# Two stages of a decoder kernel joined into one: gated-delta projection and FIR filters

## The chip, the cores and the metric

One core of one Trainium2 chip. The metric is the device time of one execution in microseconds (us). Everything is fp32.

## The reference, cut to what matters

A decoder layer over 32 sequences of 128 tokens, width 256. The change touches the first two steps of its attention part:

```python
q = silu(dwconv(hs @ Wq, conv_q))          # 4-tap causal depthwise convolutions
k = silu(dwconv(hs @ Wk, conv_k))
v = silu(dwconv(hs @ Wv, conv_v))
beta = sigmoid(hs @ Wb)
# per head and chunk of 32 tokens, with normalized k:
attn = where(strict, -(kb @ k.T), 0);  T = inv(I - attn)
# three causal depthwise FIR filters over v: 3, 15 and 64 taps
paths = [dwconv(v, fir_s), dwconv(v, fir_m), dwconv(v, fir_l), delta_path, v]
# the gate reads means and norms of the paths: rows of gW1 for one statistic are summed over 64 channels
```

Then come the delta rule, the gate, an output projection, cross attention and a mixture of experts; none of them is changed.

## The kernel before

The program is a row of stages, each a block in which all engines run their own instruction lists; a stage ends with all engines meeting at a barrier (`signals` clears the semaphores of the stage there). The stages concerned are `build_constants`, `project`, `invert_and_filter`, and then `mix_paths`.

`project` works in blocks of 512 tokens (4 sequences), `NBLK` = 8 of them, written out by `unrolled(count, (step, lag), ...)`: in turn n each engine runs its steps in the listed order, a step with lag l for block n - l. For each block PE makes q, k and v (three pairs of PSUM banks, `projections(p)`, L356), ACT scales the last tap into `conv_acc` (L419), DVE adds three taps (L479), ACT applies silu into `qkv_block` (L437), POOL squares q and k (L545), PE sums the squares and makes beta (`small`, L372 and L375), DVE keeps the sums (L493), POOL takes the power -1/2 (L552), DVE makes the decays (`decays`, L505 to L515). PE turns v (L387) and ACT keeps it in `M.value` (L451). `grams(g)` (L402) makes k k^T for two sequences, `scale_grams(g)` (L527) scales them on DVE into `decay_gram`, and SP stores them: four small DMAs of diagonal blocks to `nd` (L329) and one of 1 MB to `ndg` (L331). q and k are stored too (L320). POOL also reads the gate rows by accumulating DMAs (`gate_rows`, L559), one a turn, and after the last turn folds them in three additions (L571) and a scaling (L576).

`invert_and_filter`: DVE inverts the 32x32 blocks row by row (L701, L707), from `nd`, read back in one DMA of 2 MB (L612), into `inv`, stored at the end (L646). At the same time the filters run over 16 chunks of 16 channels: SP loads four windows of values (`load_window`, L633) and the taps in two halves (`load`, L620 and L622), PE makes 16 fp32 matmuls a chunk (L664, each recorded as two), ACT copies the result from PSUM into `M.filtered` in 12 pieces (`keep`, L677). PSUM has two buffers for this, the windows two, each half of the taps one. POOL blanks taps and windows first (L651, L652).

SP is one queue of DMA issues and waits in program order, and so is each engine's list. Before the change `M.filtered` (96 KB a partition) was allocated after `project` had freed its buffers.

Of the kernel before, what the change touches and what calls it, by code (L numbers as in the profile page):

```python
# [7 lines left out]
B, L, D = 32, 128, 256  # L8
# [6 lines left out]
GH = 512  # L15
# [225 lines left out]
def project(nc, M):  # L241

    NT = 3 * KD
    PB = 4
    with signals(nc) as signal, ExitStack() as ctx:
# [6 lines left out]
        wqkv = sb("wqkv", [128, 3, KD, D])  # L256
# [3 lines left out]
        xT = sb("xT_block", [128, 2, KD, BLK])  # L260
        conv = sb("conv_acc", [128, NT, BLK])
        qkv = sb("qkv_block", [128, 2, NT, BLK])
        squares = sb("qk_squares", [128, 2, 2 * KD, BLK])
# [3 lines left out]
        ndG = sb("decay_gram", [128, 2, BB, H, L])  # L267
        GPART = DV // NBLK
        gsum = sb("gate_rows", [80, GPART, GH])
        psum = ctx.enter_context(nc.psum_tensor("proj_psum", [128, 8, BLK], fp32))  # L270
        V_BANK, S_BANK, G_BANK = PB, PB + 1, PB + 2

# [24 lines left out]
        sel_set = sem("sel_set")  # L297
        block = ctx.enter_context(nc.Block())
# [8 lines left out]
        def _(sp):  # L307
# [25 lines left out]

            for i, w in enumerate((M.wq_dram, M.wk_dram, M.wv_dram)):
                sp.dma_start(wqkv[:, i, :, :], w.rearrange("(k p) n -> p k n", p=128)).then_inc(weights_in, 16)
# [3 lines left out]
            unrolled(NBLK, (store_qk, 3), (load_x, 0), (store_decays, 3))  # L339
            for u in range(2):  # L340
                sp.wait_ge(qk_stored[u], 32 * (NBLK // 2))
                sp.wait_ge(nd_stored[u], 16 * (NC + 1) * (NBLK // 2))

        @block.tensor
        def _(pe):
            def projections(p):
                def step(n):
# [6 lines left out]
                    for m in (2 * p, 2 * p + 1):  # L354
                        for k in range(KD):
                            mm = pe.matmul(psum[:, pair_bank(n, p, m % 2), :],  # L356
                                           wqkv[:, m // KD, k, (m % KD) * 128:(m % KD) * 128 + 128],
# [34 lines left out]
            def grams(g):  # L392
                def step(n):
# [3 lines left out]
                    for q in (2 * g, 2 * g + 1):  # L397
# [10 lines left out]
            unrolled(NBLK, (projections(0), 0), (grams(0), 2), (small, 1), (projections(1), 0), (grams(1), 2),  # L408
                     (turn_values(0), 1), (projections(2), 0), (turn_values(1), 1))

# [48 lines left out]

        @block.vector  # L460
        def _(dve):
# [3 lines left out]
            dve.memset(headsel[DV:128, 1:2], 1.0).then_inc(sel_set, 1)  # L465
            dve.wait_ge(weights_in, 7 * 16)
# [69 lines left out]

        @block.gpsimd
        def _(pool):
# [23 lines left out]
            pool.memset(gsum[:, :, :], 0.0).then_inc(gate_step, 1)  # L562
            pool.wait_ge(gate_step, 1)
            unrolled(NBLK, (gate_rows, 0), (square(0), 0), (square(1), 0), (inverse_norms, 0))


            pool.wait_ge(gate_in, 16 * NBLK)
            done = 1
            for half in (4, 2, 1):
# [3 lines left out]
                done += 1  # L573
            pool.wait_ge(gate_step, done)

            pool.tensor_scalar(M.gw1s[:, :], gsum[:, 0, :], M.stat_scale[:, 0:1], None, ALU.mult)  # L576


def invert_and_filter(nc, M):

    NFIR = len(FIRS)
    with signals(nc) as signal, ExitStack() as ctx:
        def sb(name, shape):
            return ctx.enter_context(nc.sbuf_tensor(name, shape, fp32))

        def sem(name):
            return signal(name)

        nd = sb("neg_decay_blocks", [128, NC, CB, CB])
        inv = sb("inverses", [128, NC, CB, CB])  # L590
        prod = sb("products", [128, 2, 2, (CB - 1) * (CB - 1)])
        toep = sb("toep", [REACH, 2, NFIR, QUART, TC])
        window = sb("window", [REACH, 2, NQ, B, FC])
        psum = ctx.enter_context(nc.psum_tensor("fir_psum", [128, 2, FC, NQ * B], fp32))
        SHORT = HALF - 16
        PIECES = NFIR * NQ

        nd_in = sem("nd_in")
        inv_row = [sem(f"inv_row{g}") for g in range(2)]
        inv_mul = [sem(f"inv_mul{g}") for g in range(2)]  # L600
        inv_set = sem("inv_set")
# [1942 lines left out]
```

## Time and profile before

| | us |
|---|---|
| median of 3 runs | 1626.49 (1619.87 to 1629.96) |
| the profiled execution | 1622.4 |
| its span | 1620.7 |
| PE busy, of the span | 1445.0 (89%) |
| DVE busy | 883.0 (54%) |
| ACT busy | 673.8 (42%) |
| POOL busy | 527.6 (33%) |
| mean granted clock of TensorE, of full speed | 0.89 |

The profile is of one execution. Busy time says how full an engine is over all stages; what a change in one stage is worth is read from that stage's own timeline. Times of rows are in us from the start of the span. PE's weight loads are a row of their own (PEld), SPq is SP's queue of DMA issues. "idle before" is time of the engine just before an instruction, and the arrow names what released it.

### The profile page before, as it was taken

To read this page: it belongs to the slowest core of one execution; us is meant where nothing else is said; L and a number is where in the kernel's file an instruction comes from. 1 tells how busy PE (TensorE), PEld (TensorE's weight loads), DVE (VectorE), ACT (ScalarE), POOL (GpSimd) and SP (SyncE) were. 2 spreads that over 40 slices of the span, in tenths; PEclk is the share of its full clock that TensorE was granted. 3 is DMA by queue.
4 is the path that set the end of the run, shared out by engine and by line. 5 is a ranking of instruction groups with operands and counts; after the bars stand their busy time and mean duration, and the time that the engine had idled before them with its cause. 6 is when DMAs were issued, how large, how long until landed. Compare 5 with 4: busy or idle time off the path is not lost. (4 is left out here: it accounts for less than half of the span.)

```text
span 1620.7 us, 25729 instructions
## 1 busy us (share of the span) xinstructions
PE 1445.0 (89%) x8444; PEld 1130.5 (70%) x8445; DVE 883.0 (54%) x1708; ACT 673.8 (42%) x1269; POOL 527.6 (33%) x460
## 2 busy tenths in 40 slices
PE   4999948995999999938999999997979999999995
PEld 1666638995888888727888888884656666666643
DVE  3567649944899999944434444445612212212186
ACT  3333306995777777722333333341112222222214
POOL 2443540001455555533222221120314444444311
PEclk9778755557999999968999999997989999999998
DMA  3477555454333333204222211114011111111164
GB/s 86 99 194 194 138 197 143 125 153 128 97 102 95 91 91 91 59 25 142 69 95 76 67 59 60 43 40 146 14 52 56 56 58 55 56 57 55 49 201 136
DMA packets 149355, 151.89 MB, mean 94 GB/s; under 512 B 63936, under 2 KB 115744, under 8 KB 147744
## 3 DMA queue, kind: packets, MB, share of 16 engines
q1 hardware_dynamic: 136352, 117.34, 23.9%
q0 software_dynamic: 8320, 29.37, 6.9%
q10 hardware_dynamic: 4608, 4.20, 0.7%
q8 instruction: 45, 0.74, 0.2%
q14 instruction: 30, 0.25, 0.0%
HBM read 98.43 MB, written 42.99 MB: 87 GB/s over the span
## 5 line engine op out<-in xcount | busy, mean ns | idle before, releaser
L2368 DVE TENSOR_TENSOR hidden<-unit_psum,gate 128x352 f32<-128x352 f32 x72 | 37.8, 525 | 210.6 <-ACT gate L2331 210.6
L1781 POOL TENSOR_TENSOR scores<-scores,score_max 128x1024 f32<-128x1024 f32 x32 | 60.7, 1897 | 247.9 <-DVE score_max L1709 247.9
L664 PE MATMUL fir_psum<-window,toep 96*96 96x128 f32 x512 | 116.6, 401 | 23.1 <-DMA toep<-in_fir 20.6
L677 ACT ACTIVATE filtered<-fir_psum 32x512 f32 (+1 forms) x192 | 112.7, 587 | 45.6 <-PE fir_psum L664 40.9
L664 PEld LDWEIGHTS fir_psum<-window,toep 96*96 96x96 f32 x512 | 111.6, 257 | 28.0 <-DMA window<-value 20.3
L479 DVE SCALAR_TENSOR_TENSOR conv_acc<-proj_psum,conv_taps,conv_acc 128x508 f32<-128x508 f32 (+1 forms) x144 | 95.5, 733 | 60.4 <-ACT conv_acc L419 60.4
L356 PE MATMUL proj_psum<-xT_block,wqkv 128*128 128x512 f32 x192 | 107.2, 712 | 23.5 <-DMA xT_block<-in_xT 21.1
L2299 PE MATMUL unit_psum<-wd,hiddenT 128*128 (+1 forms) x432 | 112.0, 395 | 13.6 <-issue 12.5
L2230 POOL DMA_INDIRECT unit_rows<-x_rows,token_of_slot x72 | 69.9, 970 | 127.4 <-PE unit_psum L2273 104.9
L2237 POOL DMA_INDIRECT outs<-unit_out,choice_of_slot x72 | 71.1, 987 | 99.2 <-DVE unit_out L2373 96.5
L2299 PEld LDWEIGHTS unit_psum<-wd,hiddenT 128*128 128x128 f32 (+1 forms) x432 | 76.4, 190 | 36.4 <-issue 28.5
L2282 PE MATMUL unit_psum<-wg,rowsT 128*128 x288 | 98.5, 465 | 0.6 <-ACT rowsT L2325 0.6
L2282 PE MATMUL unit_psum<-wu,rowsT 128*128 x288 | 98.1, 463 | 0.0
L356 PEld LDWEIGHTS proj_psum<-xT_block,wqkv 128*128 128x128 f32 x192 | 42.5, 233 | 71.8 <-issue 71.8
L2331 ACT ACTIVATE gate<-unit_psum 128x352 f32<-128x352 f32 x72 | 33.4, 463 | 132.1 <-PE unit_psum L2282 132.1
L1126 DVE TENSOR_REDUCE path_stats<-filtered 128x12 f32 (+1 forms) x64 | 60.3, 942 | 35.3 <-PEq L127 35.3
L2282 PEld LDWEIGHTS unit_psum<-wu,rowsT 128*128 128x128 f32 x288 | 55.3, 192 | 31.1 <-issue 1.0
L904 PEld LDWEIGHTS mix_psum<-beta_r_v_to_solution,solver_blocks 128*32 128x32 f32 x1024 | 59.3, 110 | 21.9 <-issue 16.0
L2337 ACT ACTIVATE hiddenT<-unit_psum 128x256 f32<-128x256 f32 x72 | 27.6, 383 | 112.0 <-PE unit_psum L2290 112.0
L904 PE MATMUL mix_psum<-beta_r_v_to_solution,solver_blocks 128*32 128x64 f32 x1024 | 69.6, 221 | 1.4 <-ACT beta_r_v_to_solution L1020 1.4
L552 POOL TENSOR_TENSOR qk_ssq<-qk_ssq,minus_half 128x32 f32<-128x32 f32 x8 | 43.5, 5438 | 80.3 <-DVE qk_ssq L493 80.3
L2373 DVE COPY unit_out<-unit_psum 128x256 f32<-128x256 f32 x72 | 30.6, 424 | 67.1 <-PE unit_psum L2299 67.1
(283 smaller groups left out, 3291.1 us busy)
## 6 DMA issues: line engine op xcount, KB each, us to landing
gate_rows<-in_gw1s POOLq DMA_DIRECT2D x8, 1280.0 KB, 9.8
ndg<-decay_gram SPq DMA_DIRECT2D x8, 1024.0 KB, 5.3
neg_decay_gram<-ndg SPq DMA_DIRECT2D x16, 512.0 KB, 3.6
ctxT_tiles<-in_ctxT SPq DMA_DIRECT2D x16, 512.0 KB, 3.5
gathered<-outs SPq DMA_DIRECT2D x32, 256.0 KB, 2.7
window<-value SPq DMA_DIRECT2D x32, 192.0 KB, 2.9
toep<-in_fir SPq DMA_DIRECT2D x64, 96.0 KB, 2.1
xT_block<-in_xT SPq DMA_DIRECT2D x8, 512.0 KB, 3.7
```

The source lines that it names most:

```text
L356: mm = pe.matmul(psum[:, pair_bank(n, p, m % 2), :], wqkv[:, m // KD, k, (m % KD) * 128:(m % KD) * 128 + 128], xT[:, u, k, :], start=(k == ...
L479: ins = dve.scalar_tensor_tensor(out=acc[:, :, s:L], in0=raw[:, :, 0:L - s], scalar=taps[:, c // KD, c % KD, TAPS - 1 - s:TAPS - s], in1=a ...
L552: pool.tensor_tensor(ssq[:, u, :, :], ssq[:, u, :, :], wide(wide(M.minus_half[:, 0], [128, 2 * H], 1), [128, BB, 2 * H], 1), ALU.pow).then ...
L664: mm = pe.matmul(psum[0:NFIR * QUART, u, TC * w + c, :], toep[:, w, :, :, c].rearrange("p f t -> p (f t)"), window[:, u, :, :, TC * w + c] ...
L677: act.activation(M.filtered[q * QUART:(q + 1) * QUART, f, bass.ds(n, 1), :, :].rearrange("p k b c -> p (k b) c"), psum[f * QUART:(f + 1) * ...
L904: mm = pe.matmul(psum[rows, SOLVE, at:at + DV], solver[:, u, t, h, rows], xs[:, u, at:at + DV], start=True, stop=True)
L1126: dve.tensor_reduce(stat[:, u, t, 0:12, s], fir, AX.XY, ALU.add, apply_absolute_value=mag)
L1781: pool.tensor_tensor(sc[:, i % 2, t, :, :], sc[:, i % 2, t, :, :], wide(mx[:, t, :], [128, XH, L], 2), ALU.subtract).then_inc(shifted[t], 1)
L2230: pool.indirect_dma_start(out=rows[:, u, :], out_offset=None, in_=M.x2_dram[:, :], in_offset=bass.IndirectOffsetOnAxis(ap=M.token_of[:, n: ...
L2237: pool.indirect_dma_start(out=M.outs_dram[:, :], out_offset=bass.IndirectOffsetOnAxis(ap=M.choice_of[:, n:n + 1], axis=0), in_=done[:, u, ...
L2282: mm = pe.matmul(psum[:, u, bank, 0:EH], rowsT[:, u, k, :], w[:, bass.ds(chosen["gate_up"], 1), k, :].rearrange("p e n -> p (e n)"), start ...
L2299: mm = pe.matmul(psum[:, u, DOWN, 0:D], hidT[0:HR[t], u, t, :], M.wd[0:HR[t], bass.ds(chosen["down"], 1), t, :].rearrange("p e n -> p (e n)"),
```

## The change

`project` and `invert_and_filter` become one stage, `project_and_filter`, with no barrier between. `M.filtered` is allocated before it, and the large projection buffers are views into parts of it that the filters fill late: `keep` of chunks 0 and 1 writes free memory, chunks 2 and 3 write over the weights, the first rows of the convolutions; later chunks over q, k, v, the grams, the squares and x. The filters' PSUM is that of the projection: chunk 0 uses banks 0 to 3 (projection pairs), chunk 1 banks 4 to 7 (values, sums, grams). The last half block of grams is made after chunk 0 of the filters. The read of the decay blocks is split in 7/8 and 1/8. The gate rows are read two a turn in the first turns and folded in turns 4 and 5 on POOL; they share memory with the decay blocks read back.

```diff
+        def unfiltered(f, first, last):
+            return M.filtered[:, f, first:last, :, :].rearrange("p k b c -> p (k b c)")
+        qkv = unfiltered(0, 4, 16).rearrange("p (u t n) -> p u t n", u=2, t=NT)
+        conv = unfiltered(1, 2, 8).rearrange("p (t n) -> p t n", t=NT)
+        ndG = unfiltered(1, 8, 16).rearrange("p (u q h t) -> p u q h t", u=2, q=BB, h=H)
+        squares = unfiltered(2, 8, 16).rearrange("p (u t n) -> p u t n", u=2, t=2 * KD)
+        xT = unfiltered(2, 4, 8).rearrange("p (u k n) -> p u k n", u=2, k=KD)
+        wqkv = [unfiltered(*at).rearrange("p (k n) -> p k n", k=KD) for at in ((0, 2, 3), (0, 3, 4), (2, 2, 3))]
+        nd = sb("neg_decay_blocks", [128, NC, CB, CB])
+        gsum = nd[0:80, :, :, :].rearrange("p c i j -> p (c i j)").rearrange("p (g n) -> p g n", n=GH)
+        fir_psum = psum[:, :, :].rearrange("p (u b) (c n) -> p u (b c) n", u=2, n=NQ * B)
 # SP
-            unrolled(NBLK, (store_qk, 3), (load_x, 0), (store_decays, 3))
+            for n in range(NBLK + 2):
+                if n >= 3:
+                    store_qk(n - 3)
+                if n < NBLK:
+                    load_x(n)
+                if n == NBLK - 1:
+                    sp.wait_ge(blank, 2)
+                    load(0, 0)
+                if n >= 3:
+                    store_decays(n - 3)
+            for g in range(2):
+                sp.wait_ge(v_kept[g], NBLK)
+            load_window(0, 0)
+            load_window(0, 1)
+            store_qk(NBLK - 1)
+            load(0, 1)
+            sp.wait_ge(gate_step, 5)
+            held = 4 * BB * (NBLK - 1)
+            blocks = M.nd_dram.rearrange("b h (c i) j -> (b h) c i j", i=CB)
+            for u in range(2):
+                sp.wait_ge(nd_stored[u], 16 * (NC + 1) * ((NBLK - u) // 2))
+            sp.dma_start(nd[0:held, :, :, :], blocks[0:held]).then_inc(nd_in, 16)
+            store_decays(NBLK - 1)
+            for u in range(2):
+                sp.wait_ge(nd_stored[u], 16 * (NC + 1) * (NBLK // 2))
+            sp.dma_start(nd[held:128, :, :, :], blocks[held:128]).then_inc(nd_in, 16)
+            with sp.Fori(1, NFC // 2) as j:
+                for u in range(2):
+                    load_window(j, u)
+                    load(j, u)
 # PE, after the turns (the last grams(1) left out of them)
+            for p in range(PAIRS):
+                pe.wait_ge(conv_done[p], NBLK)
+            filters(0, 0)
+            grams(1)(NBLK - 1)
+            pe.wait_ge(ssq_kept, NBLK)
+            for g in range(2):
+                pe.wait_ge(v_kept[g], NBLK)
+                pe.wait_ge(gram_scaled[g], NBLK)
+            filters(0, 1)
+            with pe.Fori(1, NFC // 2) as j:
+                filters(j, 0)
+                filters(j, 1)
 # ACT, after the turns
+            keep(0, 0)
+            keep(0, 1)
+            act.wait_ge(small_mm, NBLK)
 ...
+            keep(1, 0)
+            keep(1, 1)
+            for u in range(2):
+                act.wait_ge(qk_stored[u], 32 * (NBLK // 2))
+                act.wait_ge(nd_stored[u], 16 * (NC + 1) * (NBLK // 2))
+            with act.Fori(2, NFC // 2) as j:
+                keep(j, 0)
+                keep(j, 1)
 # DVE: the identity blocks of inv are set at the start; after the turns
-            dve.wait_ge(nd_in, 16)
+            dve.wait_ge(nd_in, 32)
 # POOL
+            gate_rows(0)
+            pool.memset(toep[:, :, :, :, :], 0.0).then_inc(blank, 1)
+            pool.memset(window[:, :, :, :, :], 0.0).then_inc(blank, 1)
+            for n in range(NBLK):
+                if 1 <= n <= 4:
+                    gate_rows((2, 4, 6, 7)[n - 1])
+                square(0)(n)
+                square(1)(n)
+                if n <= 2:
+                    gate_rows(2 * n + 1)
+                inverse_norms(n)
+                if n == 4:
+                    pool.wait_ge(gate_in, 16 * NBLK)
+                    sum_gate_rows(4, 1)
+                if n == 5:
+                    sum_gate_rows(2, 2)
+                    sum_gate_rows(1, 3)
+                    pool.wait_ge(gate_step, 4)
+                    pool.tensor_scalar(M.gw1s[:, :], gsum[:, 0, :], M.stat_scale[:, 0:1], None, ALU.mult).then_inc(gate_step, 1)
```

`sum_gate_rows(half, done)` waits for the step before and adds the upper half of the gate rows to the lower, as the loop after the turns did.

## Rows read from the trace of the kernel before

**Rows 1.** Windows by stage: busy us of each engine (instructions), clock, DMA share, GB/s.
```profile
core 0: us, PE busy (x) PEld busy (x) DVE busy (x) ACT busy (x) POOL busy (x), PEclk, DMA share, GB/s
14.00:200.00 186.00, 175.98 (x776) 111.23 (x777) 118.59 (x202) 61.65 (x91) 78.09 (x32) 0.83 0.59 150
...
217.00:237.00 20.00, 3.25 (x28) 2.69 (x26) 9.57 (x9) 0.00 (x0) 10.07 (x6) 0.50 0.51 174
...
248.00:376.00 128.00, 116.64 (x512) 111.60 (x512) 92.70 (x103) 112.70 (x192) 0.14 (x1) 0.50 0.45 131
```
**Rows 2.** Timeline, 216 to 232 us, all engines: start, us, engine, line, instruction, idle before.
```profile
216.20 0.60 ACT L451 ACTIVATE value<-proj_psum 128x512 f32<-128x512 f32 x1 [1.27 <-PE proj_psum L387]
216.63 0.49 SPq L331 DMA_DIRECT2D ndg<-decay_gram  x1
...
217.17 8.29 POOL L571 TENSOR_TENSOR gate_rows<-gate_rows 80x2048 f32<-80x2048 f32 x3
217.28 4.41 DVE L505 TENSOR_SCALAR tanh_beta<-tanh_beta 128x16 f32<-128x16 f32 x1 [2.70 <-issue]
...
225.57 1.57 POOL L576 TENSOR_SCALAR gw1s<-gate_rows,stat_scale 80x512 f32<-80x512 f32 x1
...
225.87 2.08 PE L402 MATMUL proj_psum<-qkv_block 64*128 64x128 f32 x16 [7.70 <-DVE decay_gram L527]
227.99 1.29 DVE L527 TENSOR_TENSOR decay_gram<-proj_psum,neg_decay 128x512 f32<-128x512 f32 x2 [2.27 <-PE proj_psum L402]
229.35 1.93 SPq L329 DMA_DIRECT2D nd<-decay_gram  x4
231.32 0.49 SPq L331 DMA_DIRECT2D ndg<-decay_gram  x1
```
**Rows 3.** Timeline, 241 to 271 us, all engines.
```profile
241.67 2.53 SPq L633 DMA_DIRECT2D window<-value  x4
...
248.01 14.35 PE L664 MATMUL fir_psum<-window,toep 96*96 96x128 f32 x64 [20.06 <-DMA toep<-in_fir]
...
262.92 14.68 PE L664 MATMUL fir_psum<-window,toep 96*96 96x128 f32 x64 [0.56 <-DMA toep<-in_fir]
...
270.38 14.65 ACT L677 ACTIVATE filtered<-fir_psum 32x512 f32 x24 [0.39 <-PE fir_psum L664]
```
**Rows 4.** DMA issues in short windows: KB each, us from issue to landing.
```profile
ndg<-decay_gram SPq DMA_DIRECT2D x1, 1024.0 KB, 4.3
...
neg_decay_blocks<-nd SPq DMA_DIRECT2D x1, 2048.0 KB, 8.4
...
window<-value SPq DMA_DIRECT2D x2, 192.0 KB, 3.5
...
toep<-in_fir SPq DMA_DIRECT2D x4, 96.0 KB, 2.7
...
kT<-qkv_block SPq DMA_DIRECT2D x1, 512.0 KB, 7.3
...
gate_rows<-in_gw1s POOLq DMA_DIRECT2D x8, 1280.0 KB, 9.8
```
**Rows 5.** Timeline, end of the filter stage: DVE, SP, ACT.
```profile
336.40 4.21 DVE L707 TENSOR_REDUCE inverses<-products 128x62 f32<-128x1922 f32 x2
...
361.15 0.38 SPq L646 DMA_DIRECT2D inv<-inverses  x1
...
367.80 7.31 ACT L677 ACTIVATE filtered<-fir_psum 32x512 f32 x12 [0.37 <-PE fir_psum L664]
```
**Rows 6.** Timeline, a projection turn, 163 to 180 us: PE and POOL.
```profile
163.67 6.20 PE L356 MATMUL proj_psum<-xT_block,wqkv 128*128 128x512 f32 x8
...
164.33 5.43 POOL L552 TENSOR_TENSOR qk_ssq<-qk_ssq,minus_half 128x32 f32<-128x32 f32 x1 [10.69 <-DVE qk_ssq L493]
...
171.38 3.60 PE L356 MATMUL proj_psum<-xT_block,wqkv 128*128 128x512 f32 x8
...
173.22 1.88 POOL L545 TENSOR_TENSOR qk_squares<-qkv_block 128x1024 f32<-128x1024 f32 x1 [2.44 <-ACT qkv_block L437]
...
175.79 1.89 POOL L545 TENSOR_TENSOR qk_squares<-qkv_block 128x1024 f32<-128x1024 f32 x1 [0.69 <-ACT qkv_block L437]
...
179.88 1.05 PE L372 MATMUL proj_psum<-headsel,qk_squares 128*128 128x2 f32 x8
```

More of the change, by code:

```diff
@@ L297, in project @@
         sel_set = sem("sel_set")
+        nd_in = sem("nd_in")
+        inv_row = [sem(f"inv_row{g}") for g in range(2)]
+        inv_mul = [sem(f"inv_mul{g}") for g in range(2)]
+        inv_set = sem("inv_set")
+        inv_stored = sem("inv_stored")
+        blank = sem("window_blank")
+        toep_in = [sem(f"toep_in{w}") for w in range(2)]
+        window_in = [sem(f"window_in{u}") for u in range(2)]
+        half_done = [sem(f"fir_half_done{w}") for w in range(2)]
+        fir_kept = [sem(f"fir_kept{u}") for u in range(2)]
         block = ctx.enter_context(nc.Block())
@@ L407, in _, with grams_but_last, filters @@
             pe.wait_ge(sel_set, 1)
-            unrolled(NBLK, (projections(0), 0), (grams(0), 2), (small, 1), (projections(1), 0), (grams(1), 2),
+            def grams_but_last(n):
+                if n < NBLK - 1:
+                    grams(1)(n)
+            unrolled(NBLK, (projections(0), 0), (grams(0), 2), (small, 1), (projections(1), 0), (grams_but_last, 2),
                      (turn_values(0), 1), (projections(2), 0), (turn_values(1), 1))
+            def filters(j, u):
+                n = 2 * j + u
+                pe.wait_ge(window_in[u], 16 * NQ * (j + 1))
+                pe.wait_ge(fir_kept[u], PIECES * j)
+                for w in range(2):
+                    pe.wait_ge(toep_in[w], 32 * (n + 1))
+                    for c in range(TC):
+                        mm = pe.matmul(fir_psum[0:NFIR * QUART, u, TC * w + c, :], toep[:, w, :, :, c].rearrange("p f t -> p (f t)"),
+                                       window[:, u, :, :, TC * w + c].rearrange("p q b -> p (q b)"), start=True, stop=True)
+                    mm.then_inc(half_done[w], 1)
+            for p in range(PAIRS):
[3 more added lines that the diff above has]
+            pe.wait_ge(ssq_kept, NBLK)
+            for g in range(2):
+                pe.wait_ge(v_kept[g], NBLK)
[4 more added lines that the diff above has]
+                filters(j, 1)
         @block.scalar
@@ L465, in _ @@
             dve.memset(headsel[DV:128, 1:2], 1.0).then_inc(sel_set, 1)
+            dve.memset(inv[:, :, :, :], 0.0).then_inc(inv_set, 1)
+            dve.wait_ge(inv_set, 1)
+            for c in range(NC):
+                ins = dve.memset(inv[:, c, :, :].rearrange("p k i -> p (k i)")[:, 0:CB * CB:CB + 1], 1.0)
+            ins.then_inc(inv_set, 1)
+            dve.wait_ge(inv_set, 2)
             dve.wait_ge(weights_in, 7 * 16)
@@ L560, in gate_rows, with sum_gate_rows @@
                                max_dma_last_dim=8192).then_inc(gate_in, 16)
[L562 to L569, printed above, removed]
+            def sum_gate_rows(half, done):
                 pool.wait_ge(gate_step, done)
@@ L651, in _ @@
+            pool.memset(gsum[:, :, :], 0.0).then_inc(gate_step, 1)
+            pool.wait_ge(gate_step, 1)
+            gate_rows(0)
             pool.memset(toep[:, :, :, :, :], 0.0).then_inc(blank, 1)
             pool.memset(window[:, :, :, :, :], 0.0).then_inc(blank, 1)
[L654 to L668 removed]
```

186 lines of the change are left out of this document (61 added, 125 removed).

## The prediction

> **What bounds the kernel now.** I read the windows by stretch first, then the timeline at the seam of the two stages, then the landings of the DMAs there. The windows [rows 1] cut the first 420 us by stage: the projection keeps PE busy 176 of 186 us; from 217 to 237 PE is busy 3.25 us in 20 and ACT not at all; from 248 to 376 PE and ACT are both nearly full (116.6 and 112.7 of 128). So PE bounds the projection, nothing bounds the seam, and PE and ACT hold each other in the filter stage. The reader is to see in the timeline [rows 2] why the seam is empty. The last values are kept at 216.8, which is all that a filter window needs. After that come the decays: DVE's small scaling takes 4.41 us beside POOL's gate sum, the last grams run on PE at 225.87, DVE scales them until 229.3, SP issues four small stores and a 1 MB one (231.32). That store lands 4.3 us later [rows 4], at 235.6; then come the barrier, the read of the decay blocks, a wait for POOL to blank the tiles, four windows from 241.67, and the first filter matmul at 248.01 [rows 3]. From there ACT and PE run in step: two chunks take PE 14.68 us with its waits and ACT's last copy ends at 367.80 + 7.31 = 375.1 [rows 5], and the stage with it. DVE's inversion ended at 336.4 + 4.2 = 340.6 and is not the limit. What starts the filters earlier is therefore worth its full time, as long as the rest of the stage keeps its pace of about 7.49 us a chunk (chunk 2 at 270.38 to the end at 375.1 on ACT is 104.7 us for 14 chunks) [rows 3, 5].
>
> **The projection turns.** Buffers only move, so PE, ACT and DVE have the same instructions. POOL changes. Removed at the end: three gate sums and a scaling, 8.29 + 1.57 us from 217.17 [rows 2]. They were beside the last decays, which start no filter any more. Added to turns 4 and 5: the first sum, about 4.5 us of the 8.29 (DVE's one scaling stood 4.41 us behind it), then 3.8 + 1.6 = 5.4 us. Before the squares POOL has 3.5 us (norms end at 164.33 + 5.43 = 169.8, the first square starts at 173.22; 2.44 of it is idle, the rest a gate issue) [rows 6]; so the squares come 1.0 and 1.9 us late. In the turn shown the second square ended at 177.7 and PE read it at 179.88 [rows 6]: 1.9 us of need against 2.2 us of cover, so I count zero, and 0 to 2 us if the cover is gone. Gate reads go out twice a turn in turns 0 to 2, each waiting for the landing of the one before, ahead of the inverse norms; a gate read lands in 9.8 us (median) [rows 4], a turn's norms and squares fill most of that, and POOL stood 10.7 us idle ahead of the norms [rows 6]: zero. The blanking of the tiles on POOL and the identity blocks on DVE go to the start, before the first convolutions: zero. SP gets four filter loads in turn 7, about 2 us of issue, ahead of the stores of block 4, for which it then waits on DVE anyway: zero.
>
> First the row, then a page: DVE's scaling of 128x16 numbers took 4.41 us, from just after POOL's sum began to just as its first piece ended [rows 2]. The Trainium skill, "SBUF — State Buffer", section "Who interferes with whom", says that VectorE's two-port modes and GpSimd share a port pair under an exclusive lock, held for a whole instruction; this trace agrees. By that rule sums in mid-turn can hold DVE's decays by up to 4.5 us; by the order of the rows they end before the decays start or push them by 1 to 1.5 us, in front of a convolution that has later cover. The sum stands.
>
> **The first window.** SP has issued the store of block 6 by 217.1 (216.63 + 0.49) and the values are kept at 216.8. Four window DMAs take 2.53 us to issue [rows 3]; the last starts at 219.1 and lands 3.5 us later: 222.6 [rows 4]. They stand behind the 1 MB store issued at 216.63, which lands at 221, so I take 223.2. Late bound: the slowest landing of a store in a busy stretch, 7.3 us, gives 226.4. The filter taps are there since turn 7. Chunk 0 takes half of 14.35 us [rows 3], 7.2, to F = 230.4.
>
> **The new wait.** PE then does the last grams, 2.1 us, and DVE the scaling, 1.3 us [rows 2]: with hand-overs F + 3.5 = 233.9. Only then SP can store block 7, and SP is one queue: the taps of chunk 1 (second half waits for F, two issues, 1.0 us), the read of 7/8 of the decay blocks at F + 1.1, the stores of block 7 (1.97 us, then the 1 MB store at F + 5.5), a wait for that store to land, the read of the last eighth (0.35), and only behind it the windows and taps of chunk 2. Who waits for that is PE. The store alone would land 4.3 us after issue, F + 9.8. Queued behind the 7/8 read, which lands at F + 1.1 + 8.4 x 7/8 = F + 8.5, it needs up to 1 MB at that read's pace, 4.2 us: F + 12.7 [rows 4]. I take F + 11.7, near the late end, since the store is issued 3 us before the read has landed: 242.1. Then 0.4 for the last read, 2.53 for four windows, 0.6 to the second tap issue, and its landing of 2.7 us: chunk 2 starts on PE at 248.3. PE is done with chunk 1 at 233.9 + 7.2 = 241.1 and idles 7 us. ACT's copies of chunk 1 end at 248.5, so ACT idles too until 255.5.
>
> **The rest.** In the kernel before chunk 2 started at 262.92 [rows 3]. From there the two programs do the same in the same order, so the shift is 262.9 - 248.3 = **14.6 us**. It arrives at the end of the stage if nothing else is late. The inversion starts when the last blocks are in, about 245.5, as before, and ends at 340.7. The store of the inverses was issued at 361.15 behind the last taps; 14.6 earlier is 346.6, landing about 6 to 8 us later, by 355. ACT ends at 360.5. Both have about 6 us in hand. ACT waits for the stores of q, k and the decays before it writes over them in chunk 4 (about 270 on ACT, landed by 242): nothing. One barrier less is inside the 14.6, not beside it.
>
> The sum: profiled execution 1622.4 (its span is 1620.7) - 14.6 = 1607.8. That execution lies 4.1 below the median of 1626.49, so against the median: **1611.9**. Bounds of the two unknown landings: early (222.6, F + 9.8) saves 2.5 more, gain 17.1; late (226.4, F + 12.7) costs 4.2, gain 10.4. So 1609.4 to 1616.1 before the spread of the runs (1619.87 to 1629.96).
>
> **Rival A, PE's clock returns.** The granted clock is 0.50 from 217 to 376, 1.2 GHz, though PE is busy 91% of the filter stage [rows 1]. With the 30 us hole gone it might be granted 2.4 GHz in the filters. Then chunk 0 and chunk 2 each end 3.6 us earlier, and ACT alone sets the pace, 7.31 instead of 7.49 over 13 chunks, 2.3 us: gain 24.1, 1602.4. Against it: 128 us of dense filters never raised it. The Trainium skill, "TensorE: Matmul & The Clock Gate", section "What's actually happening", says sustained activity releases the throttle; by that rule the rival would be the outcome, and the row of this stage speaks against it. Chance 0.06.
>
> **Rival B, slower.** POOL's late squares (turns 4 to 6) leave PE waiting before the small matmuls, and PE comes back at the low clock for the rest of the projection. Eight projection matmuls take 6.20 us at the low clock and 3.60 at the high one [rows 6]; two of three such groups in a turn are fast now, so a turn costs 5.2 us more. It decides from three turns on (14.6 / 5.2 = 2.8); all five from turn 4 give 26.0 - 14.6 = +11.4: 1637.9. For it: the cover is only 2.2 us and the added sums use 1.9 of it. Against it: in the turn shown the low-clock group (163.67) is followed by a high-clock one (171.38), so a dip is made good within the turn. Chance 0.06.
>
> **Rival C, the hole only moves.** SP's queue blocks on the 1 MB store so long that chunk 2 starts no earlier than before: that needs the store to land 14.6 us later than I say, at F + 26. No landing in the rows is over 8.4 us. If so: 1626.5. Chance 0.05.
>
> **How the numbers follow.** My forecast, gain 10.4 to 17.1, has 0.83. A measurement of this kernel can tell about 1%, 16.3 us, from no change; so 14.6 (0.9%) sits just inside. Over 1% faster: rival A, and 0.30 of the forecast, its early end with the spread of runs, together 0.36. Within 1%: the rest of the forecast and C, 0.58. Slower by over 1%: 0.06 for the part of B and unforeseen contention beyond its price. The range 1603 to 1620 takes in both bounds and the spread of the runs, and A nearly; B and C lie outside.
>
> **What the profile after would show.** Right: first filter matmul about 223, DVE's last gram scaling about 232.5 to 234, PE idle some 7 us before chunk 2 with taps or windows as releaser, that chunk at 246 to 252, stage end near 360, clock 0.50 throughout, small matmuls of turns 5 and 6 without a wait for squares. Wrong: a first filter matmul after 227, a PE gap of 10 us or more at chunk 2, projection turns longer than before, a stage end set by the inverses' store rather than ACT, or a granted clock of 1 in the filters.

## The result and the profile after

Twenty executions of each kernel: the kernel before 1623.77 us in the median (1619.87 to 1629.96), the changed one 1621.25 (1609.98 to 1622.97). The ratio of the means (1624.24 and 1618.70) is 0.9966, 95% interval 0.9953 to 0.9980: 5.5 us faster, 3.2 to 7.6. The medians alone differ by 2.5 us, because the executions of the changed kernel lie in two groups, twelve from 1620.5 to 1623.0 and eight from 1610.0 to 1617.3. The prediction was 1611.9, in a range from 1603 to 1620. The direction was right, the size was not. The forecast was subtracted from 1626.49, the median of three executions; from the 1623.77 of twenty the same gain would give 1609.2. The profiled execution after took 1622.37 us, its span is 1620.6, and the one before had 1622.4 and 1620.7: these two profiles show no difference in sum, and have to be read stage by stage.

The seam on the timeline after, all engines, whole lines (start, us, engine, line, instruction, idle before). Views into `M.filtered` carry its name, and all PSUM carries the name `proj_psum`; L477 are the grams, L498 the filters, L569 their copies.

```profile
220.29 0.60 ACT L555 ACTIVATE value<-proj_psum 128x512 f32<-128x512 f32 x1 [1.27 <-PE proj_psum L462]
220.73 0.51 SPq L351 DMA_DIRECT2D ndg<-filtered  x1
221.34 6.35 SPq L372 DMA_DIRECT2D window<-value  x8
221.36 0.17 DVE L644 TENSOR_SCALAR tanh_beta<-tanh_beta 128x16 f32<-128x16 f32 x1 [2.68 <-issue]
...
228.29 7.30 PE L498 MATMUL proj_psum<-window,toep 96*96 96x128 f32 x32 [6.03 <-DMA window<-value]
...
235.52 1.88 PE L477 MATMUL proj_psum<-filtered 64*128 64x128 f32 x16
...
236.51 0.35 SPq L402 DMA_DIRECT2D neg_decay_blocks<-nd  x1
237.45 1.29 DVE L666 TENSOR_TENSOR filtered<-proj_psum,neg_decay 128x512 f32<-128x512 f32 x2 [13.85 <-PE proj_psum L477]
238.82 4.84 SPq L349 DMA_DIRECT2D nd<-filtered  x4
...
239.24 7.30 PE L498 MATMUL proj_psum<-window,toep 96*96 96x128 f32 x32 [1.84 <-DVE filtered L666]
243.70 3.49 SPq L351 DMA_DIRECT2D ndg<-filtered  x1
...
251.42 0.31 SPq L406 DMA_DIRECT2D neg_decay_blocks<-nd  x1
252.06 2.52 SPq L372 DMA_DIRECT2D window<-value  x4
...
258.05 4.26 PE L498 MATMUL proj_psum<-window,toep 96*96 96x128 f32 x18 [11.51 <-DMA toep<-in_fir]
...
362.88 7.31 ACT L569 ACTIVATE filtered<-proj_psum 32x512 f32 x12 [0.37 <-PE proj_psum L498]
```

Five things are to be seen against [rows 2, 3, 5]. The last values are kept at 220.9 instead of 216.8, by the same instructions. From there to the first filter matmul it is 7.4 us instead of 31.2, so the old hole is gone. DVE's small scaling takes 0.17 us instead of 4.41, since POOL adds nothing beside it. But a new hole of 11.5 us stands ahead of chunk 2, and SP's lines show what comes before it: the four small stores take 4.84 us to issue instead of 1.93, the 1 MB store 3.49 instead of 0.49, and SP then waits for the landing until 251.42. And ACT ends at 370.2 instead of 375.1: of 14.6 us forecast, 4.9 arrive at the end of the stage.

Two windows of 3 us in that place (columns as in [rows 1]) show the DMA engines nearly full (the share is the last but one number):

```profile
239.00:242.00 3.00, 2.76 (x13) 2.79 (x14) 0.00 (x0) 2.88 (x6) 0.00 (x0) 0.75 0.98 268
242.00:245.00 3.00, 3.00 (x15) 3.00 (x15) 0.00 (x0) 0.91 (x2) 0.00 (x0) 0.50 0.97 219
```

The 4.9 us then vanish. The path mixing takes the same in both (350.3 us from barrier to barrier after, 350.5 before). The cross attention does not. Its window, from barrier to barrier, first of the kernel before, then of the changed kernel:

```profile
725.89:1105.96 380.07, 358.41 (x2496) 317.24 (x2496) 165.18 (x353) 130.03 (x224) 90.68 (x64) 0.94 0.23 73
```
```profile
720.92:1105.94 385.02, 364.37 (x2496) 321.74 (x2496) 164.06 (x353) 130.13 (x224) 90.65 (x64) 0.92 0.23 72
```

The same 2496 matmuls keep PE busy 6 us longer at a mean granted clock of 0.92 instead of 0.94. The clock column of the whole trace has 60.7 us of that stage at 1.2 GHz, and 49.0 before. Eight projection matmuls take 6.20 us at the low clock and 3.60 at the high one [rows 6]; by that, an estimate, 42% of each us at the low clock is lost, and 11.7 us more of it cost 4.9 us, which is all of the difference.

### The profile page after: what moved, and what is told of

Its sections match the earlier page's. It is cut to its first block and busy times, and to the rows that moved or that the text cites. A ratio compares the mean times of both kernels' runs of the same rounds, so it can differ in the third digit from the quotient of the medians.

```text
span 1620.6 us, 25691 instructions
## 1 busy us (share of the span) xinstructions
PE 1453.7 (90%) x8444; PEld 1138.4 (70%) x8445; DVE 878.0 (54%) x1708; ACT 673.9 (42%) x1269; POOL 527.5 (33%) x460
## 5 line engine op out<-in xcount | busy, mean ns | idle before, releaser
L1818 POOL TENSOR_TENSOR scores<-scores,score_max 128x1024 f32<-128x1024 f32 x32 | 60.7, 1896 | 247.9 <-DVE score_max L1746 247.9
L498 PE MATMUL proj_psum<-window,toep 96*96 96x128 f32 x512 | 116.7, 401 | 22.0 <-DMA toep<-in_fir 11.5
L498 PEld LDWEIGHTS proj_psum<-window,toep 96*96 96x96 f32 x512 | 111.6, 256 | 26.9 <-DMA toep<-in_fir 15.6
L431 PE MATMUL proj_psum<-filtered 128*128 128x512 f32 x192 | 106.1, 705 | 24.4 <-DMA filtered<-in_xT 22.0
L569 ACT ACTIVATE filtered<-proj_psum 32x512 f32 (+1 forms) x192 | 112.7, 587 | 36.6 <-PE proj_psum L498 32.1
L618 DVE SCALAR_TENSOR_TENSOR filtered<-proj_psum,conv_taps,filtered 128x508 f32<-128x508 f32 (+1 forms) x144 | 95.5, 734 | 56.3 <-ACT filtered L523 56.3
L431 PEld LDWEIGHTS proj_psum<-filtered 128*128 128x128 f32 x192 | 42.1, 231 | 72.5 <-issue 72.5
```

What stands on the lines that cost most here:

```text
L431: mm = pe.matmul(psum[:, pair_bank(n, p, m % 2), :], wqkv[m // KD][:, k, (m % KD) * 128:(m % KD) * 128 + 128], xT[:, u, k, :], start=(k == ...
L498: mm = pe.matmul(fir_psum[0:NFIR * QUART, u, TC * w + c, :], toep[:, w, :, :, c].rearrange("p f t -> p (f t)"), window[:, u, :, :, TC * w ...
L569: act.activation(M.filtered[q * QUART:(q + 1) * QUART, f, bass.ds(n, 1), :, :].rearrange("p k b c -> p (k b) c"), fir_psum[f * QUART:(f + ...
L618: ins = dve.scalar_tensor_tensor(out=acc[:, :, s:L], in0=raw[:, :, 0:L - s], scalar=taps[:, c // KD, c % KD, TAPS - 1 - s:TAPS - s], in1=a ...
L1818: pool.tensor_tensor(sc[:, i % 2, t, :, :], sc[:, i % 2, t, :, :], wide(mx[:, t, :], [128, XH, L], 2), ALU.subtract).then_inc(shifted[t], 1)
```

## Experiments

Absolute times compare badly from profile to profile, so the table counts from one event that all kernels share: K, the end of the last copy of values. "End" is the barrier that closes the filter stage. us, one profile each, and the ratio to the kernel before where it was timed.

| kernel | K | chunk 0 starts | chunk 2 starts, from K | end, from K | ratio (interval) |
|---|---|---|---|---|---|
| before | 216.8 | 248.0 | 46.1 | 158.6 | |
| e11 before again | 220.0 | 251.0 | 46.2 | 158.8 | |
| e4 before, new gate schedule | 220.1 | 245.3 | 40.0 | 152.7 | 0.9986 (0.9971 to 1.0002) |
| changed | 220.9 | 228.3 | 37.2 | 149.7 | 0.9966 (0.9953 to 0.9980) |
| e8 changed again | 213.9 | 221.1 | 36.7 | 149.3 | 0.9949 (0.9934 to 0.9963) |
| e7 only grams first | 220.3 | 227.3 | 37.5 | 150.1 | 0.9957 (0.9941 to 0.9973) |
| e10 read whole, behind the stores | 213.2 | 221.0 | 37.5 | 150.2 | 0.9975 (0.9963 to 0.9986) |
| e1 bulk read early | 218.4 | 225.8 | 35.0 | 147.6 | 0.9955 (0.9938 to 0.9972) |
| e2 windows first | 217.0 | 224.5 | 29.5 | 142.5 | 0.9931 (0.9911 to 0.9951) |
| e3 grams first, queue reordered | 214.9 | 222.2 | 28.7 | 141.2 | 0.9922 (0.9905 to 0.9939) |
| e5 read last | 213.7 | 221.4 | 25.2 | 143.4 | 0.9916 (0.9893 to 0.9938) |
| e9 read in quarters | 220.2 | 227.4 | 24.9 | 140.5 | 0.9914 (0.9898 to 0.9931) |

Equal kernels agree within 0.5 us in the last two columns of times, although K itself moves by 7 us. The profiles with pauses (e6, e12, e13 and e14 below), whose pause comes after this stage, have 36.8, 37.0 and 37.0 us to chunk 2 for the changed kernel and 46.0 for the kernel before. So the change is worth 158.7 - 149.5 = 9.2 us at the end of this stage.

**e1: the bulk read early.** SP's read of 7/8 of the decay blocks moves ahead of the wait for chunk 0.

```diff
             store_qk(NBLK - 1)
-            load(0, 1)
             ... (the read of blocks[0:held])
+            load(0, 1)
             store_decays(NBLK - 1)
```

> The 7/8 read of the decay blocks goes out before the wait for chunk 0's first half, about 7 us earlier. In the changed kernel the four small stores of block 7 took SP 4.84 us to issue and the 1 MB store 3.49 us (1.93 and 0.49 in the kernel before), and SP was free at 251.4. Theory A (the stores are held up by the read in front of them on SP's queue of the DMA engines): both issues return to about 2 and 0.5 us, SP is free some 4 us earlier, chunk 2 starts about 254 instead of 258.05, the filter stage ends about 366 instead of 370.2. Theory B (the stores are slow to issue for another reason, such as their new place in memory): issues stay at 4.8 and 3.5 us and chunk 2 starts within 1 us of 258.

SP's queue in its profile:

```profile
236.50 2.55 SPq L349 DMA_DIRECT2D nd<-filtered  x4
239.09 1.38 SPq L351 DMA_DIRECT2D ndg<-filtered  x1
246.19 0.31 SPq L406 DMA_DIRECT2D neg_decay_blocks<-nd  x1
```

Issue falls from 8.3 to 3.9 us, though not quite to the 2.5 of theory A: that theory, in the main. The stage ended at 366.0, as expected, but half of that is an earlier K; from K the move is worth 2 us and not 4, because the early read now stands behind the windows and the q and k stores, and the taps of chunk 1 behind it: chunk 1 began 14.8 us after chunk 0 instead of 10.9.

**e2: windows and taps of chunk 2 ahead of the wait for the stores**, besides e1's order.

```diff
+            load_window(1, 0)
             store_decays(NBLK - 1)
+            load(1, 0)
             ... (wait for the stores, read of the last eighth)
+            load_window(1, 1)
+            load(1, 1)
```

> As the early bulk read, and besides the windows and taps of chunk 2 are issued before the wait for block 7's stores, the last eighth of the decay blocks is read behind them. Theory A (PE's gap ahead of chunk 2 is SP's queue standing in that wait): PE starts chunk 2 within 1 us of the end of chunk 1, at about 247 instead of 258, the stage ends at about 359 and the inversion, whose start stays near 252, ends at about 347. Theory B (transfers or ACT's copies hold chunk 2 anyway): chunk 2 starts after 252 and the stage ends after 364.

PE in its profile: one piece from chunk 1 on, with no gap ahead of chunk 2.

```profile
239.09 14.72 PE L502 MATMUL proj_psum<-window,toep 96*96 96x128 f32 x64 [5.25 <-DMA toep<-in_fir]
```

Chunk 2 starts at 246.5, right behind chunk 1, and the stage ends at 359.5: theory A, both times as expected. Against e1 it is 5.1 us more from K. The new hole was SP standing in a wait with chunk 2's loads behind it.

**e3: the last grams ahead of chunk 0** on PE, block 7's decays stored ahead of the taps of chunk 1, chunk 2's windows ahead of the wait, one read of 2 MB.

```diff
 # PE
-            filters(0, 0)
             grams(1)(NBLK - 1)
+            filters(0, 0)
 # SP, after store_qk(NBLK - 1)
+            store_decays(NBLK - 1)
+            load(0, 1)
+            load_window(1, 0)
             ... (wait for the stores; the two reads of parts of blocks are taken out)
+            sp.dma_start(nd[:, :, :, :], blocks).then_inc(nd_in, 16)
+            load(1, 0)
+            load_window(1, 1)
+            load(1, 1)
```

> The last grams run before chunk 0 of the filters, where PE waits for windows anyway; block 7's decays are stored before the taps of chunk 1, the windows of chunk 2 go ahead of the wait for those stores, and the decay blocks are read back in one DMA. If the new wait was the whole of the shortfall beyond the projection, chunk 0 starts at about 228 to 229, chunks follow without a gap, chunk 2 starts at about 243 and the stage ends at about 355, 15 us earlier than in the changed kernel; the median is then about 20 us below the kernel before, ratio 0.987. If the stores in front of the windows' traffic delay chunk 0 by 3 us or more, or the early chunks are then limited by taps, the stage ends later than 360.

```profile
222.15 7.33 PE L498 MATMUL proj_psum<-window,toep 96*96 96x128 f32 x32 [3.20 <-DMA window<-value]
233.24 7.30 PE L498 MATMUL proj_psum<-window,toep 96*96 96x128 f32 x32 [3.76 <-DMA toep<-in_fir]
243.56 14.35 PE L498 MATMUL proj_psum<-window,toep 96*96 96x128 f32 x64 [3.02 <-DMA toep<-in_fir]
```
```profile
222.99 4.07 SPq L349 DMA_DIRECT2D nd<-filtered  x4
227.10 0.49 SPq L351 DMA_DIRECT2D ndg<-filtered  x1
```

Chunk 2 starts at 243.6 and the stage ends at 356.1, near the 243 and 355 expected, but in part by an early K of 214.9. "Without a gap" was wrong: PE waits 3.8 us for the taps of chunk 1, which now stand behind the stores, and 3.0 for those of chunk 2, behind the 2 MB read. The gaps are small but add up to 6.8 us. The run is 0.9922, not the 0.987 expected. SP's rows hold something else: the four small stores took 4.07 us to issue although no read stood in front of them (3.83 in e5, 3.81 in e9). In front stood the eight windows and the stores of q and k, 2.1 MB issued from 215.4 on. So it is not the read as such that holds SP, and the 1 MB store, which took 3.49 us in the changed kernel, took 0.49 here.

**e4: POOL's new gate schedule alone**, in the kernel before (its listing as in the change, without the blanking).

> The kernel before with only POOL's new schedule of the gate rows: two reads a turn in turns 0 to 2, sums in turns 4 and 5, nothing at the end. In the changed kernel the projection reached its last kept values at 220.9 instead of 216.8. Theory A (the doubled gate reads or the mid-turn sums lengthen the projection): the last values come at 220 or later here too, and the stage's end moves from 236 to about 238 (the end sums no longer slow the decays, which gives back up to 5 us on the other side: net 0 to minus 3). Theory B (the 4 us are a later first load and two dips of the granted clock that lasted one step longer, by chance of the phase): the last values come at 216 to 218, the stage ends about 231 and the run is 3 to 5 us faster than the kernel before.

K came at 220.1. By the letter that speaks for theory A, but e11 has K at 220.0 with the old schedule, and e1, e2, e3 and e8 have it at 214 to 218 with the new one; the schedule does not decide it. What the profile does show is the seam. DVE's scalings and the last grams of this kernel:

```profile
220.60 0.17 DVE L505 TENSOR_SCALAR tanh_beta<-tanh_beta 128x16 f32<-128x16 f32 x1 [2.69 <-issue]
...
222.99 2.08 PE L402 MATMUL proj_psum<-qkv_block 64*128 64x128 f32 x16 [1.48 <-DVE decay_gram L527]
```

And one of the decays, first in the kernel before and then here:

```profile
221.94 2.20 DVE L512 TENSOR_TENSOR decay<-beta_r,qk_ssq 128x16 f32<-128x16 f32 x1
```
```profile
221.02 0.17 DVE L512 TENSOR_TENSOR decay<-beta_r,qk_ssq 128x16 f32<-128x16 f32 x1
```

The grams start 2.9 us after K, against 9.1 in [rows 2] (225.87 - 216.8), and the end of the stage comes 6.0 us earlier from K. So two thirds of what the change is worth at this barrier can be had without joining the stages. In the runs it shows as 0.14%, 2.3 us, with an interval (-0.3 to 4.7 us) that takes in no change and leaves out the 6.0. Behind the barrier nothing was lost in e4's profile: from the last copy of the filters to the end it took 1244.6 us, and 1245.6 and 1245.2 in the two profiles of the kernel before. Where the rest of the 6.0 us went in the runs is open; it can lie ahead of K, which the runs do not show apart.

**e5: the 2 MB read behind the taps of chunk 2**, otherwise as e3.

```diff
             load_window(1, 0)
+            load(1, 0)
             ... (wait for the stores, read of nd)
-            load(1, 0)
             load_window(1, 1)
```

> As the kernel with the last grams first, but the 2 MB read of the decay blocks goes behind the taps of chunk 2. Theory A (the DMA engines, 0.93 to 1.01 busy from 224 to 236 there, hold the taps: those of chunk 2 took over 6 us from issue to PE's start): taps of chunk 2 land about 2.5 us after issue, chunk 2 starts at 240 to 241 counted with chunk 0 at 222 (21.4 us before), the stage ends about 3 us earlier, at about 353; the inversion starts some 4 us later, about 247, and ends at 342, still hidden. Theory B (PE's own chain holds chunk 2): it starts 21 us or more after chunk 0, the stage end does not move.

```profile
231.80 14.32 PE L498 MATMUL proj_psum<-window,toep 96*96 96x128 f32 x64 [3.09 <-DMA toep<-in_fir]
251.92 10.40 PE L498 MATMUL proj_psum<-window,toep 96*96 96x128 f32 x46 [5.79 <-DMA toep<-in_fir]
```

The taps of chunk 2 come in time and it starts 17.5 us after chunk 0, without a gap, so theory A holds for it. The hole has moved to chunk 3, whose taps now stand behind the read: 5.8 us. The stage ends 2.2 us later from K than in e3, where I expected 3 us earlier.

**e6: a pause of 4.7 us ahead of the cross attention**, in the changed kernel.

```diff
+        pause(nc, M)      # a stage of its own: POOL blanks 128x4096 elements
         attend(nc, M)
```

> The changed kernel with an empty stage of about 4.3 us (one blank of 4096 elements on POOL, 3.5, and a barrier) between the path mixing and the cross attention. Over 20 executions the changed kernel was 1610 to 1623 us, eight of them under 1618; in its profile the cross attention took 385.0 us with 60.7 us at the low clock, in the kernel before 380.1 with 49.0. Theory A (the length of the cross attention hangs on where its start falls against the steps of the granted clock): with the start moved back to where the kernel before had it, it takes about 380 us and the added 4.3 us cost nothing in the median, within 1 us of 1621. Theory B (the 5 us are scatter from execution to execution, whatever the start): the median rises by about 4 us and the single runs reach 1627.

Twelve executions: median 1623.37 (1612.02 to 1626.05), ratio to the kernel before 0.9991 (0.9974 to 1.0009), while the control e8 on the same chip had 0.9949. Between the two ratios lie 6.8 us, and 4.1 between this one and the first set's 0.9966: the pause costs about its length, 4.7 us, or a little more; theory A, that it would cost nothing, falls. In its profile the cross attention took 382.0 us, between the two values that it should have told apart.

**e7: only PE's order changed** (e3's first part), SP's order as in the change.

> The changed kernel with only PE's order changed: the last grams before chunk 0 of the filters; SP's order stays. Theory A (what holds chunk 2 is the chain of grams, scaling and stores behind chunk 0): the stores go out 2 to 3.5 us earlier and chunk 2 starts about 254.5 instead of 258.05 (26.5 us after chunk 0 instead of 29.8). Theory B (SP's queue and the DMA engines hold it; the scaled grams were there 1.4 us before SP came to the stores): at most 2 us, chunk 2 starts 28 us or more after chunk 0.

```profile
236.67 5.42 SPq L349 DMA_DIRECT2D nd<-filtered  x4
242.13 4.02 SPq L351 DMA_DIRECT2D ndg<-filtered  x1
250.43 0.31 SPq L406 DMA_DIRECT2D neg_decay_blocks<-nd  x1
```
```profile
227.27 14.35 PE L498 MATMUL proj_psum<-window,toep 96*96 96x128 f32 x64 [2.07 <-DMA window<-value]
257.82 4.48 PE L498 MATMUL proj_psum<-window,toep 96*96 96x128 f32 x19 [16.21 <-DMA toep<-in_fir]
```

Theory B: counted from chunk 0 SP reaches the stores 1.1 us earlier, then takes 1.1 us more to issue them, and chunk 2 starts 30.5 us after chunk 0 (29.8 in the changed kernel). PE gains 3.8 us at chunk 1 and waits 16.2 instead of 11.5 at chunk 2. The chain of grams and scaling was not what bound.

**e8: the changed kernel again.**

> The changed kernel once more, unaltered, as a control on the same chip. If the 4.1 us by which its projection was longer (last values kept at 220.9, 216.8 before) are scatter of the granted clock, this profile has the last values anywhere from 215 to 221, as three kernels with the same projection had them at 214.9, 217.0 and 218.4; if they belong to the change, at 220 or later. Its cross attention is expected between 379.5 and 385 us. From chunk 0 to chunk 2 it takes 29.8 us again, within 1 us.

K at 213.9, 29.5 us from chunk 0 to chunk 2, cross attention 381.6: the 4.1 us of the projection were scatter.

**e9: the read in four quarters**, each ahead of one half of the taps of chunks 2 and 3, otherwise e3.

```diff
+            read_blocks(0)          # nd[:, c] <- blocks[:, c], 512 KB
+            load_half(1, 0, 0)
+            read_blocks(1)
+            load_half(1, 0, 1)
+            read_blocks(2)
+            load_window(1, 1)
+            load_half(1, 1, 0)
+            read_blocks(3)
+            load_half(1, 1, 1)
```

> As the kernel with the last grams first, but the 2 MB read of the decay blocks goes in four reads of 512 KB, each ahead of one half of the taps of chunks 2 and 3. Read in one piece ahead of them it cost 3.0 us at chunk 2, behind chunk 2's taps it cost 5.8 us at chunk 3. If the loss is the time that taps stand behind the read on the DMA engines, no tap now stands behind more than a quarter (2048 KB took 9.3 us, so about 2.3): chunk 2 starts 18 to 20 us after chunk 0, chunk 3 follows within 1.5 us of its end, and the stage ends 131 to 132.5 us after chunk 0 began (133.9 and 135.7 in the two others). If the loss is not the read, chunk 2 or 3 waits 3 us or more again.

```profile
237.95 14.35 PE L511 MATMUL proj_psum<-window,toep 96*96 96x128 f32 x64 [3.25 <-DMA toep<-in_fir]
255.52 6.67 PE L511 MATMUL proj_psum<-window,toep 96*96 96x128 f32 x29 [3.22 <-DMA toep<-in_fir]
```

Half right. Chunk 2 starts 17.7 us after chunk 0 without a gap of its own, but chunk 3 still waits 3.2 us, over the 1.5 allowed, and the stage ends 133.3 after chunk 0. From K it is the shortest of all stages here, 140.5, 18.2 less than before; its run (0.9914) can't be told from e3's and e5's.

**e10: nothing read ahead of the stores**, all 2 MB behind them, otherwise the changed kernel.

```diff
-            sp.dma_start(nd[0:held, :, :, :], blocks[0:held]).then_inc(nd_in, 16)
             store_decays(NBLK - 1)
             ... (wait for the stores)
-            sp.dma_start(nd[held:128, :, :, :], blocks[held:128]).then_inc(nd_in, 16)
+            sp.dma_start(nd[:, :, :, :], blocks).then_inc(nd_in, 16)
```

> The changed kernel with the read of the decay blocks no longer split: nothing is read ahead of block 7's stores, all 2 MB behind them. Theory A (the 7/8 read in front held the stores: SP took 4.84 + 3.49 us to issue them, and got free 15.9 us after chunk 0's end): without it SP issues them in about 2.5 us and is free again about 10 to 11 us after chunk 0's end, as my forecast's early bound had it; the taps of chunk 2 then stand behind 2 MB of read instead of 256 KB, which gives 4 to 6 us back, so chunk 2 starts about 27 to 31 us after chunk 0 (29.8 and 29.5 in the two profiles of the changed kernel) and the run is the same. Theory B (stores are slow here whatever is in front): issue stays over 6 us and SP is free no earlier than 15 us after chunk 0's end.

```profile
231.74 1.93 SPq L349 DMA_DIRECT2D nd<-filtered  x4
233.71 1.01 SPq L351 DMA_DIRECT2D ndg<-filtered  x1
238.78 0.34 SPq L402 DMA_DIRECT2D neg_decay_blocks<-nd  x1
```
```profile
250.74 11.50 PE L494 MATMUL proj_psum<-window,toep 96*96 96x128 f32 x51 [11.32 <-DMA toep<-in_fir]
```

Theory A in both parts. SP issues in 2.9 us and is free 10.5 us after the end of chunk 0 (15.8 in the changed kernel, 14.9 in e8). The taps of chunk 2 then stand behind 2 MB, and it starts 29.7 us after chunk 0, as if nothing had happened. The split neither helps nor harms chunk 2; it moves the same traffic from behind the wait to in front of it.

**e11: the kernel before again**, one profile.

> The kernel before, unaltered, for a second profile. From the last kept values to the start of chunk 2 it took 46.1 us (216.8 to 262.9); the changed kernel took 37.2 and 36.7. I expect 46 within 0.5 us here, and the last values anywhere between 214 and 221, as in the changed kernel's two profiles (220.9 and 213.9), if the length of the projection is scatter. Its cross attention is expected at 379 to 385 us, one half of its time at the low clock more or less.

46.2 us from K to chunk 2, K at 220.0, cross attention 379.7 us.

**e12 to e14: longer pauses, and a pause in the kernel before.** The same `pause` with two and three blanks in the changed kernel (8.3 and 11.9 us), and with one in the kernel before (4.7 us), one profile each.

> The changed kernel with an empty stage of about 8.2 us ahead of the cross attention. So far the cross attention took 379.5 to 380.1 us in three profiles of kernels with the old seam (it began at 723 to 729) and 379.9 to 385.0, mean 383.2, in nine with the joined stage (began at 708 to 721). Theory A (its length hangs on when it begins, in us from the program's start): begun after 722 it takes 380.5 or less. Theory B (it hangs on the joined stage itself or is scatter): 381.5 or more is as likely as before.

> The changed kernel with an empty stage of about 11.7 us ahead of the cross attention, so that it begins at 725 to 733. Theory A (length by the start): 380.5 us or less. Theory B: 381.5 or more is as likely as in the changed kernel.

> The kernel before with an empty stage of about 4.7 us ahead of the cross attention, which then begins at 727 to 734. Theory A (length by the start): still 380.5 us or less. Theory B (belongs to the kernel): also 380.5 or less; only a value of 382 or more would show that the pause itself lengthens it and speak against reading anything from the pauses.

The cross attention began at 728.6, 732.2 and 734.5 us and took 379.1, 379.4 and 382.0. The first two are as theory A has it. The third is the value of which I had written that it speaks against reading the pauses, so the question stays open.

## Why the prediction was wrong

**What bounds, and where the gain comes from**: right. At fixed K the first filter matmul comes 23.8 us earlier, and what is won at chunk 2 arrives at the end of the stage in full: from chunk 2's start to the barrier it is 112.5 us before and after. The inversion (its last step ended at 350.7, ACT at 370.2) and the store of the inverses, issued at 356.33, stayed hidden. The granted clock was 0.50 through all of the filters in e8, and so it was in the changed kernel's first profile but for the stretch from 237.1 to 240.5, so rival A did not come. It was the rival that followed the Trainium skill's "TensorE: Matmul & The Clock Gate", section "What's actually happening"; the measurement, 0.50 with PE 91% busy for 128 us [rows 1], goes against it for these matmuls.

**The first window**, forecast 6.4 us after K: 7.4 and 7.2 measured. The term was 0.9 us too small. SP took 3.63 us to issue the four windows of chunk 0, where I had 2.53 from [rows 3], and the DMA engines were 94% busy from K to the first filter matmul, with the store of block 6 just ahead. That this traffic held the windows is likely, but no run took it away.

**The new wait is the step that failed.** I put SP free at F + 11.7, with F + 12.7 as the late bound (F is the end of chunk 0). It was F + 15.8 and, in e8, F + 14.9. I had lengthened the landing of the 1 MB store by the 7/8 read in front, but had priced that read itself and SP's issue as if each had the queue alone. These are the read's landing and that of the 1 MB store, in the changed kernel and then the read's in e8:

```profile
neg_decay_blocks<-nd SPq DMA_DIRECT2D x1, 1792.0 KB, 10.9
ndg<-filtered SPq DMA_DIRECT2D x1, 1024.0 KB, 7.7
```
```profile
neg_decay_blocks<-nd SPq DMA_DIRECT2D x1, 1792.0 KB, 9.8
```

Two terms were too small. The first is SP's own issue: I kept the 1.97 and 0.49 us of [rows 2], and with 1.8 MB queued in front SP was held while it issued, 8.3 us in all for the five DMAs (7.0 in e8). The second is the read: I took 8.4 x 7/8 = 7.4 us from the row of a read that had the queue to itself, and it took 10.9 and 9.8. The 1 MB store then landed 4.0 and 4.2 us behind it, as my late bound had it (4.2), so counted this way the read's landing is most of the miss (3.3 of 4.1 us, 2.2 of 3.2 in e8). The two are not separated here; e10 takes the read away, and both go: SP issues in 2.9 us and is free at F + 10.5, inside my bounds. My two bounds both came from rows in which little was queued in front, so neither held the case. After that wait the windows and taps took 6.6 us (7.3 in e8) where I had 6.2.

In sum at fixed K: 14.6 forecast, less 1.0 for the first window (0.8 in e8), 4.1 for the wait (3.2), 0.4 behind it (1.1) and 0.1 for chunk 0 itself gives 9.0 (9.4 in e8), and 9.0 and 9.5 were measured at chunk 2. Of the signs of being wrong the PE gap of 10 us or more at chunk 2 came (11.5), and, by the late K alone, a longer projection and a first filter matmul after 227 (228.29). Rival C, "the hole only moves", had 0.05 and described the mechanism: of the 20 us that PE was idle for windows and taps 11.5 came back, and it was only the price, all or nothing, that made it look far.

**The counting of time was wrong as well.** I subtracted an absolute start in the one profile from another. K lies anywhere from 213.2 to 220.9 in the profiles of these kernels, with the same matmuls, mostly in step with the time at the low granted clock ahead of it: 68.5 us where K is 213.9 and 86.2 where it is 220.9. Two profiles of one kernel (220.9 and 213.9) differ by more than the change is worth.

**Behind the stage.** 9.2 us at the barrier became 5.5 us (3.2 to 7.6) in one set of runs and 8.3 us (6.0 to 10.7) in the other. The first is less than the barrier says. The cross attention took 379.5 to 380.1 us in three profiles with the old seam, and 379.9 to 385.0, mean 383.2, in nine with the joined one and no pause, always in step with its time at 1.2 GHz (48 to 49 us against 49 to 61). That 3.4 us would close most of the gap of 3.7. Whether it hangs on when the stage begins is open: e6 and e14 are against a simple rule, e12 and e13 for one. The longer stage goes with the granted clock; why the clock falls there is not shown. And it is not the whole account of the runs: e4 falls short of its barrier by 3.7 us as well, with a cross attention as short as before (379.5).

**POOL and the gate rows**: the mid-turn sums cost nothing that can be told from the scatter of K, as forecast. At equal time at the low clock ahead of K (85.8 to 86.3 us) K came at 220.0 and 220.7 with the old schedule (e11, e14) and at 220.1 to 220.9 with the new one (e4, e7, e9, e12, e13 and the changed kernel). So rival B did not come in the profiles; whether the schedule changes how often the clock is low is not shown. But I valued the removal of the end sums at zero, since they were "beside the last decays, which start no filter any more". For the joined kernel that is right. e4 shows that in the kernel before they were worth 6.0 us at the barrier, which I did not ask.

## What to carry to other kernels

When a barrier goes, the wait that replaces it sits in one engine's queue, and everything written behind it waits too: list that queue in order, and put the loads of the next tile ahead of the wait (e2 against e1: 5 us for the loads of one tile). With the DMA engines full, as here, the bulk transfer delayed what followed wherever it stood; moving it mostly chose which tile waited (e3, e5, e9, e10), and a large transfer queued in front held the issuing engine itself. A landing taken from a row in which the queue was quiet was too short here by a quarter to a third. Compare profiles from a shared event close to the change, not from the program's start.

## What the runs showed of the hardware

- SP's time to issue a DMA hangs on what is queued in front of it: the same four 64 KB stores took 1.93 us with a short queue, 3.38 to 5.42 right behind a read of 1.8 MB (changed kernel, e7, e8) and 3.81 to 4.07 right behind eight windows and two stores of 512 KB (e3, e5, e9); the same 1 MB store took 0.49 us and, behind the read, 3.49 to 4.02.
- A read of 2 MB took 8.4 us from issue to landing with nothing in front (8.9 in e10); 1.75 MB of it with the stores of block 7 right behind took 9.8 to 10.9 (changed kernel, e7, e8), and 13.2 and 13.5 in e2 and e1, where it also stood behind the windows and the stores of q and k.
- A filter stage that keeps PE busy 91% of 128 us ran at a granted clock of 0.50, 1.2 GHz, throughout [rows 1].
- One program's projection, PE nearly full, took 7.0 us more or less from one execution to the next (K at 213.9 and 220.9), and its time at the low clock up to K was 68.5 and 86.2 us.
- DVE's scaling of 128x16 numbers took 4.41 us beside POOL's addition and 0.17 without it, 26 times as long, and 6 us of the old seam hung on it and on the other decays behind it, one of which took 2.20 us where it takes 0.17 without the addition.
